# Reordering the first two tiles of the last stage of a fused decoder layer, on all engines

**Trace summary.** How to read it: one execution, slowest core, us unless ns; L and a number is a source line. 1 busy time by engine, 2 the same in 40 slices (tenths; PEclk the granted TensorE clock), 3 DMA queues, 4 the chain that set the end, 5 groups by cost and what they waited for, 6 DMA issues and landing times.

```text
span 727.6 us, 11766 instructions
## 1 busy us (share of the span) xinstructions
PE 703.4 (97%) x3477; PEld 526.5 (72%) x3484; DVE 470.0 (65%) x831; ACT 426.1 (59%) x919; POOL 279.6 (38%) x206
## 2 busy tenths in 40 slices
PE   6989999999999999999999999999999997999996
PEld 5868668668677686686686776758667765788884
DVE  5887557466476575574575665467678787665564
ACT  5458668667686685686776866853656662211111
POOL 5573250270171162153143168644725643111111
PEclk9999999999999999999999999999999999999999
DMA  8666436436426336335344277718542603131101
GB/s 289 177 187 217 114 82 200 118 78 206 124 69 199 102 94 196 88 109 172 111 116 124 70 230 222 248 61 285 193 144 88 217 17 117 62 110 60 59 29 59
DMA packets 55732, 98.97 MB, mean 136 GB/s; under 512 B 10896, under 2 KB 21392, under 8 KB 54800
## 3 DMA queue, kind: packets, MB, share of 16 engines
q1 hardware_dynamic: 55408, 98.13, 43.7%
q10 hardware_dynamic: 288, 0.39, 0.2%
HBM read 56.41 MB, written 16.65 MB: 100 GB/s over the span
## 4 chain that ended last, share of the span: by engine, by line
PE 64%; issue 16%; DVE 7%; POOL 7%; DMA 2%; ACT 2%; SPq 2%; POOLq 0%; DVEq 0%; ACTq 0%
PE bank L469 39%; PE bank L595 8%; PE bank L609 8%; PE bank L565 8%; POOL xb L1205 2%; SPq L253 2%; DVE st L1459 1%; POOL mv L1186 1%; POOL x1s L1192 1%; PE bank L521 1%; POOL wb_lo L1197 1%; DMA w_raw<-in_wqkv 1%; DMA xres<-in_x 1%; DVE wb_lo L1517 1%; DVE x1s L1506 1%
## 5 line engine op out<-in xcount | busy, mean ns | idle before, releaser
L863 ACT ACTIVATE probs<-bank 128x512 f32<-128x512 f32 x256 | 152.2, 597 | 118.3 <-PE bank L595 115.1
L1385 DVE TENSOR_REDUCE m_col<-bank 128x1 f32<-128x512 f32 x256 | 172.7, 687 | 75.1 <-PE bank L565 74.4
L868 ACT ACTIVATE bank<-bank,m_col 128x512 f32<-128x512 f32 x256 | 169.2, 661 | 18.5 <-DVE m_col L1385 16.7
L469 PE MATMUL bank<-big_hi,w_hi 128*128 128x512 f32 x384 | 156.6, 408 | 6.3 <-DVE big_lo L1280 6.3
L469 PE MATMUL bank<-big_lo,w_hi 128*128 128x512 f32 x384 | 152.5, 397 | 0.0
L469 PE MATMUL bank<-big_hi,w_lo 128*128 128x512 f32 x384 | 151.2, 394 | 0.0
L565 PE MATMUL bank<-kp,qp 96*128 96x512 f32 x256 | 101.3, 396 | 0.7 <-ACT bank L868 0.7
L595 PE MATMUL bank<-qp,kp 98*128 98x512 f32 x256 | 101.0, 398 | 0.0
L469 PEld LDWEIGHTS bank<-big_hi,w_hi 128*128 128x128 f32 x384 | 73.3, 191 | 24.9 <-DVE big_lo L1280 6.3
L469 PEld LDWEIGHTS bank<-big_hi,w_lo 128*128 128x128 f32 x384 | 72.8, 190 | 17.0
L469 PEld LDWEIGHTS bank<-big_lo,w_hi 128*128 128x128 f32 x384 | 73.5, 192 | 14.8
(11 more groups left out here) (139 smaller groups left out, 1101.7 us busy)
## 6 DMA issues: line engine op xcount, KB each, us to landing
w_raw<-in_wqkv SPq DMA_DIRECT2D x7, 1536.0 KB, 8.1
c_raw<-in_ctx SPq DMA_DIRECT2D x16, 512.0 KB, 4.1
qp<-q_hi SPq DMA_DIRECT2D x128, 64.0 KB, 2.0
kp<-k_hi SPq DMA_DIRECT2D x124, 64.0 KB, 2.0
big_raw<-in_xT SPq DMA_DIRECT2D x16, 256.0 KB, 5.7
qp<-q_lo SPq DMA_DIRECT2D x64, 64.0 KB, 2.0
c_scratch<-c_q SPq DMA_DIRECT2D x16, 256.0 KB, 2.2
r_all<-r_scratch SPq DMA_DIRECT2D x64, 64.0 KB, 2.0
```

The lines of the kernel that those rows point to most:

```text
L469: mm = nc.tensor.matmul(dst, lhs[a], rhs[b], start=(k == 0 and n == 0) if first is None else False, stop=(k == last_k and n == 2))
L863: nc.scalar.activation(probs[:, j, t, :], bank(ST0 + i % 2), ACT.Exp).then_inc(sem["exp_ok"], 1)
L868: nc.scalar.activation(bank(max_bank(s, n)), bank(max_bank(s, n)), ACT.Exp, bias=m_col[:, n:n + 1], accum_out=l_col[:, 1 - par, n:n + 1]). ...
L1385: nc.vector.reduce_max(m_col[:, n:n + 1], bank(max_bank(s, n)), AX, negate=True).then_inc(sem["rowmax"], 1)
```

**Old kernel.**

| what | value |
|---|---|
| median of 3 runs | 728.88 us (728.86 to 729.34) |
| profiled execution: time / span | 729.37 / 727.6 us |
| TensorE (PE) busy | 703.4 us (97%) |
| VectorE (DVE) / ScalarE (ACT) / GpSimd (POOL) busy | 470.0 / 426.1 / 279.6 us |
| granted TensorE clock, mean | 0.998 |
| TensorE busy in 600 to 620 us of the span | 15.50 of 20.00 us |

**Task.**

```python
x = _layernorm(x + attention(x, 32 heads))            # qkv, softmax, output projection
q1 = fake_quant(x, s1, z1); q2 = fake_quant(ctx, s2, z2)
x = _layernorm(x + q1 @ q2)                           # round, clip to 0..255
logits = x @ W_router.T; probs = softmax(logits)      # 8 experts, top 2, renormalised
h = einsum("nd,erd->ner", x, A); hw = h * combine[:, :, None]
x = _layernorm(x + x @ W_base.T + b_base + einsum("ner,eor->no", hw, B) * 2.0)
```

**Change tried.** The calls of the first two tiles of the last stage are put in another order on all four engines; no operation, tile or bank is altered. On TensorE, the transposes of quantised tile 7 no longer have an explicit wait for the split low-rank tile ahead of them, and `hidden(1)` moves from ahead of `base(1, ...)` to between those transposes and `experts(0)`. On VectorE, `route(0)`, the even slices of the second weight half, `split_hw(0)`, `split_x2T(1, 1)` and `route(1)` move forward, and `product_stats(6)` and `second_mean(6)` move behind `output_sum(0)`. ScalarE and GpSimd follow.

```diff
--- before.py
+++ after.py
@@ -782,7 +782,7 @@
                 mm.then_inc(sem["c_mm" if h else "c_half"], 1)
 
             def last_step(n, par, i, more):
-                if not isinstance(n, int) or n >= 1:
+                if not isinstance(n, int) or n >= 2:
                     hidden(n)
                 base(n, par, 0)
                 if more:
@@ -790,8 +790,8 @@
                 transpose_hw(n)
                 base(n, par, 1, more)
                 if isinstance(n, int) and n == 0:
-                    pe.wait_ge(sem["hwtlo_ok"], 1)
                     transpose_c1(NT - 1)
+                    hidden(1)
                 experts(n, par, (0, 1) if more else (1,))
                 if isinstance(n, int) and n == 0:
                     context_product(NT - 1)
@@ -1031,16 +1031,16 @@
             for k in range(2, 6):
                 round_wb(1, k)
             scale_product(6)
-            centre_c1(7)
             for k in range(6, KT):
                 round_wb(1, k)
+            centre_c1(7)
+            copy_x2T(1)
             normalise_x2(5)
+            copy_c1T(7)
+            exp_logits(1)
+            scale_product(7)
+            normalise_out(0, 0)
             normalise_x2(6)
-            copy_x2T(1)
-            copy_c1T(7)
-            normalise_out(0, 0)
-            scale_product(7)
-            exp_logits(1)
             normalise_x2(7)
             copy_x2T(2)
             normalise_out(1, 1)
@@ -1242,16 +1242,16 @@
             rstd2(4)
             rstd1(7)
             split_wb(1, 1)
-            add_correction(7)
             split_wb(1, 3)
-            rstd2(5)
             split_wb(1, 5)
             split_wb(1, 7)
-            rstd2(6)
+            rstd2(5)
             pool.wait_ge(sem["bt_in"], 32)
             add_bias(0, 0, 0)
+            add_correction(7)
             add_bias(1, 1, 0)
             rstd("ve3", "rstd3", 1, 0)
+            rstd2(6)
             rstd2(7)
             rstd("ve3", "rstd3", 2, 0)
             with pool.Fori(1, NT // 2) as i:
@@ -1635,20 +1635,20 @@
             residual_sum(7)
             first_mean(7)
             split_x2T(0, 0)
+            row_correction(6)
+            route(0)
+            split_wb(1, 0)
+            quantise(7)
             add_product(5)
-            row_correction(6)
-            split_wb(1, 0)
-            route(0)
-            quantise(7)
             split_wb(1, 2)
             product_stats(5)
             second_mean(5)
             split_wb(1, 4)
+            split_hw(0)
+            split_wb(1, 6)
+            row_correction(7)
+            split_x2T(1, 1)
             add_product(6)
-            row_correction(7)
-            split_wb(1, 6)
-            product_stats(6)
-            second_mean(6)
 
             def output_sum(n, par, i):
                 dve.wait_ge(sem["c_mm"], n + 1)
@@ -1688,11 +1688,11 @@
                 nc.vector.tensor_scalar(r3[:, par, 512:1024], r3[:, par, 512:1024], mv[:, 0, 2:3], mv[:, 0, 3:4], ALU.mult, ALU.add).then_inc(sem["o_second"], 1)
 
 
-            split_hw(0)
-            split_x2T(1, 1)
+            route(1)
             output_sum(0, 0, 0)
+            product_stats(6)
+            second_mean(6)
             add_product(7)
-            route(1)
             product_stats(7)
             second_mean(7)
             split_hw(1)
```

**Predicted.** The prediction took TensorE to bound the kernel in the first two tiles of the last stage: five waits, 6.17 us, less about 0.4, gave near 5.8 us off 728.88, so 723.1 us, range 721.9 to 725.4.

**Effect.** New time over old: 0.9961, so close to no change.

| | before | changed |
|---|---|---|
| median of 20 runs | 728.94 us | 725.93 us |
| ratio to before, 95% interval | | 0.9961 (0.9952 to 0.9969) |
| profiled execution: time / span | 729.37 / 727.6 us | 726.08 / 724.3 us |
| granted TensorE clock, mean | 0.998 | 0.995 |

What follows compares the result with a forecast made beforehand.

Steps and rivals of the forecast that it cites:

- TensorE sets the pace through its five pauses: First two tiles of the last stage: TensorE is busy except for five stops, 6.17 us together, nearly all to be removed.
- The routing of tile 1 no longer waits: Low-rank products of tile 1 on TensorE: routing starts some 15 us earlier, so the last wait, 1.58 us, goes.
- the copy no longer waits: Quantised tile 7: about 3.4 us of other products cover the 1.0 us copy of its transposes, removing 0.80 us.
- The third and fourth slice are ready near 598 and 600 us: Second weight half, tile 0: even slices precede the statistics of tile 6, removing slice waits of 0.72 and 1.58 us, mostly.
- the one for the low-rank tile: Before the transposes of quantised tile 7: they need no longer wait for the split low-rank tile, 1.49 us.
- but for 0.4 us: Allowance subtracted from the 6.17 us of waits, because one slice wait may stay.
- the overlap with GpSimd: Third slice: VectorE's split meets GpSimd's bias pass of tile 0, priced at 0 to 1.2 us of wait.
- Everything behind shifts with it, because TensorE limits that loop: After the first two tiles: later work moves earlier too, as loads of tiles 2 and 3 also get free earlier.
- The other side: Copy of x2T for tile 2 comes late by more than the 6 us won: 731 us; slower had chance 0.02.
- The chance of 0.94 for faster: Whole kernel: probability given to a faster time, beside 0.04 for within 0.2% and 0.02 for slower.

**Why the prediction was wrong.**

**The cause of the measured outcome.** The new order takes the waits for the routing of tile 1 and for the copied transposes off TensorE (1.72 and 0.84 us shorter in the trace), and a wait for ScalarE between the two halves of tile 0 (0.79 us). These are nearly all of the 3.3 us between the two traces, 3.0 us by the median. The rest of the forecast gain is missing for two reasons, and each is enough by itself. The last two weight slices come from VectorE later than before (5.46 and 8.24 us behind the start of half 1 of tile 0, for 3.66 and 6.92), since their splits run beside GpSimd's passes over whole tiles and take 2.70 and 2.33 us in place of 0.68. And VectorE's own list, up to the routed product of tile 2, is as long as TensorE's path with its waits: at the output sum of tile 1, ahead of that product, VectorE no longer waits for TensorE, as it did for 0.42 us before. With the slices made early (half 1 of tile 0 shrank from 9.95 to 5.54 us) the kernel took 726.04 us. With VectorE's statistics cut by about 4 us (16 columns read in place of 512) and the slices left late it took 725.98, and VectorE stood 3.24 us for TensorE at that output sum. With both changes the kernel took 721.42 us, without any recorded wait of TensorE in that region.

**TensorE sets the pace through its five pauses.** Right for the kernel before, but it stopped six times: five pauses were 6.17 us in sum, and a sixth of 0.60 us, ahead of half 1 of tile 0, was overlooked. There TensorE waited for ScalarE to scale the product of tile 6. ScalarE had stood 3.62 us for the routing of tile 0; with that routing early on VectorE, the scaling began at 590.91 us for 594.41, and 0.79 us came off. So 0.8 of the 3.0 us that were won were in no term of the sum, which is luck.

**The routing of tile 1 no longer waits, 1.58 us; the copy no longer waits, 0.80 us.** Right: the two parts became 1.72 and 0.84 us shorter. The routing began 10.7 us earlier (609.70 for 620.38), not some 15, and was done before base half 0 of tile 1 began. It needs the product of router and low-rank weights of tile 1, hidden(1), early on TensorE, and its own place early on VectorE; the second was not tested by itself. With only hidden(1) put back, VectorE stood in front of route(1) with all its norm work behind it, and the kernel took 729.67 us, 3.7 more than the changed kernel and 0.1% slower than the kernel before (ratio 1.0014, 1.0004 to 1.0024).

**The third and fourth slice are ready near 598 and 600 us, so their waits and the one for the low-rank tile go, but for 0.4 us.** This step failed first. They were ready at 601.81 and 604.59 us, and half 1 of tile 0 up to the transposes of tile 7 took 9.95 us for 10.11 before: 0.16 us won where 3.79 were expected less 0.4. Two terms were mis-sized. Slice 4, the third, stands behind the statistics of tile 5 and their trip to GpSimd, and so started at 599.11 us, too late to be ready by 598. And the overlap with GpSimd was priced at 0 to 1.2 us for one slice, while it stretched two, by 2.02 and 1.65 us. The row that the forecast had, 2.78 us beside a pass for 0.68 alone, gave the right price; it should have been charged to both. Of the 4.41 us by which this half got shorter with the slices ahead of those statistics, 3.58 came already when only the GpSimd passes were held back (6.37 us), so the overlap was the larger of the two.

**Everything behind shifts with it, because TensorE limits that loop.** This step was wrong too, and what it left out would have held the time at 726 us even with the slices on time. It was read from TensorE's waits in the kernel before, and they say nothing of how much room the other engine has. In the changed kernel that room is 2.17 us at the low-rank product of tile 1 and none at the output sum behind it. With GpSimd's passes held back until the slices were split, TensorE got 3.6 us earlier to tile 1 and waited 2.1 us there for the low-rank tile; the passes stretched VectorE's next two operations from 1.23 and 1.22 to 3.28 and 3.36 us. The time was 726.32 us. That is the pace of VectorE: in the changed kernel and the three variants that only got slices earlier, it ended the routed product of tile 2 between 38.4 and 39.1 us behind the start of half 1, whatever TensorE did meanwhile. The list holds waiting too: VectorE stood 1.76 us for ScalarE's copy for tile 2, and 0.66 us for GpSimd at each set of statistics.

**The other side: VectorE held up by the GpSimd passes and the norm chain, so that the copy for tile 2 comes late, 731 us.** The cause was the right one, the place and the size were not. The passes held VectorE up, but ScalarE had copied tile 2 at 625.02 us, 1.8 us before TensorE's next product of that tile at 626.82; what came late were the two slices. A part of this mechanism was given no place in the sum. The chance of 0.94 for faster was borne out by the sign; the range was too narrow, because its upper end still asked for 3.5 us of gain.

**The passes of GpSimd.** In the traces of this case a VectorE operation with two inputs in the on-chip buffer, or a copy to fp32r, took up to 2.1 us longer beside a GpSimd tile pass (3.36 us for 1.22). The Trainium skill, GPSIMD Engine Reference, section Key points, says that GpSimd shares its buffer interfaces with VectorE and contends with its instructions that have two such inputs or run in a two-port mode; the split at 2.70 us beside a pass, and at 0.68 with the pass moved behind it, agrees. Statistics paid nothing: in the kernel before, a pair of them ran wholly beside a pass in 1.28 us, which is its time alone. GpSimd, then VectorE:

```profile
575.66 2.94 POOL L1192 TENSOR_TENSOR x1s<-x1s,corr 128x1024 f32<-128x1024 f32 x1 [2.95 <-ACT quant L927]
```

```profile
576.24 1.28 DVE L1459 BATCH_NORM_STATS2 st<-x1s 128x6 f32<-128x512 f32 x2
```

**The clock.** In the changed kernel the granted clock was 0.50 (the lower level, 1.2 GHz) in 602 to 604 us, after the pause of 2.54 us. It cost little of the time there, as slice 6 wasn't ready before 604.59 us anyhow. With only one GpSimd pass left early, the clock stayed at 1.00 after an equal pause. How much of the give-back elsewhere is the clock's, apart from the wait, was not measured by itself. Among the 20 runs of the changed kernel the mean granted clock lay between 0.992 and 0.998, and the two runs below 0.995 (0.993 and 0.992) are the two slowest, 729.73 and 728.20 us.

**What to carry to other kernels.**

Before pricing a reorder by the pauses of the busiest engine, add up the list of the engine that feeds it to the next point where they meet: if that list arrives when the busy engine does, pauses taken away come back one stage later. A pass of GpSimd over a tile is to be charged to VectorE's sums, differences and copies beside it: here moving the passes only chose which of them paid. A place beside VectorE's statistics, which paid nothing, would be the one to try; no run here did. When single fixes each give nothing, try two together before giving up the theory: here it was 0, 0 and 4.5 us. The 4.5 us are not a gain to be had by order alone, as the statistics were cut to 16 of 512 columns to show the bound.

**What was not expected of the hardware.**

- Equal pauses of TensorE did not have equal effects on its clock: after 2.54 us it fell to 0.50 in 602 to 604 us in the changed kernel and stayed at 1.00 in that stretch in the kernel that holds GpSimd's second and third pass back until the slices are split (one trace of each). In the kernel before, recorded pauses of up to 1.58 us left it at 1.00.
- The price of GpSimd's passes moved with them and didn't shrink. In the changed kernel the three passes stretched the two slice splits and a copy of x2T to 2.70, 2.33 and 2.45 us, for 0.68, 0.68 and 0.69 alone: 5.4 us. Held back until the slices were split, they stretched that copy and the two operations behind it to 2.71, 3.28 and 3.36 us, for 0.69, 1.23 and 1.22: 6.2 us.
